# The reciprocal root of seven layer norms: on VectorE, from the number's bits, in place of ScalarE's square root

## The chip, the cores and the metric

The kernel runs on one core of a Trainium2 chip. A core has TensorE (matrix products and transposes, results in PSUM), VectorE, ScalarE (functions from a table that has to be loaded), GpSimd (here it issues gathers) and SyncE (here it issues the other DMAs). Each engine works through its own list of instructions in order; they meet at semaphores. The metric is the time of one execution in microseconds, and the time of a kernel is the median of its runs.

## The reference, cut to what matters

A batch of 16 sequences of 750x128 goes through five stages. Seven layer norms over 64 channels lie between them:

```
h  = relu(windows(x) . (filt * W_k) + b_k)            # (16, 742, 64)
h += lru(layernorm(h))                                # norm 1: z
h += product_key_attention(layernorm(h))              # norm 2: n1
x1 = layernorm(h)                                     # norm 3
x_ = layernorm(x1, norm1_g, norm1_b)                  # norm 4: xh
x1 += hashed_attention(x_)
y  = layernorm(x1, norm2_g, norm2_b)                  # norm 5
h += x1 + mlp(y)
n2 = layernorm(h)                                     # norm 6: n3
h += layernorm(n2 + mixture_of_experts(n2), gamma, beta)   # norm 7: y

layernorm(x) = (x - mean) / sqrt(var + 1e-5)
```

## The kernel before, in words

One sequence is one step b, 0 to 15. Its 742 tokens lie as 6 tiles of 128 partitions, so a statistic of a norm is a 128x6 array: one number for each token, six numbers in each partition. The work on a sequence has three parts: **stage A** (norms z and n1), the product-key attention's look-up of values, and the **rest** (causal attention, hashed attention, MLP, experts: norms 3 to 7). `pipeline` interleaves them by hand: in turn i of the loop every engine does stage A of sequence i+1 and the rest of sequence i-1, and between them, at named beats, the steps of the look-up of sequence i. A step is made of `exponents` and `add_up` on TensorE (L1178 to L1180, L1192), `shares` on ScalarE (L919, an exponential) and `left_out` on VectorE (L1800). Other work at the beats is the top-k of sequence i+1 on VectorE (`pick`), and `weigh`: ScalarE multiplies 16 gathered rows (L909), VectorE adds them up (L1772). `plan_of` places all of it by a table of beats and costs; the table and the plan are the same before and after. The loop runs over turns 1 to 14; turns 0 and 15 are written out, and so are stage A of sequence 0 ahead of them and the rest of sequence 15 behind them, which run with nothing beside them.

`norm` on VectorE is the same seven times: sum (L1507), times -1/64 (L1509), subtract the mean (L1511), square (L1513), sum (L1515), and L1517 makes var + eps. Then it waits for ScalarE: `take_root` stands at the beat of each norm in ScalarE's list and writes the square root (L845). VectorE takes its reciprocal (L1519) and multiplies (L1521). The buffer is `lnv` in stage A and `ln2` in the rest (`ln` in the profile): rows 0 to 3 hold the mean, the variance, the root, and the reciprocal.

Where the norms stand: z at a1, n1 at a7, norms 3 and 4 one behind the other at l0, norm 5 at n0 (written to `tmp`), norm 6 at n2 and n3 (`n2`; `n` in the profile), norm 7 at y0. Behind all but the last two things follow at once: TensorE transposes the result (L1085), and ScalarE copies the transposes from PSUM (L838, L840). Norm 7 leads to the stored result, and behind it in VectorE's list comes what is left of the top-k.

The square root and the exponential are in different tables, and so is the logarithm. The compiler puts a table load (ACT_TABLE_LOAD) before an activation whose table is not in place; it stands in ScalarE's list ahead of the activation and its wait.

Of the kernel before, what the change touches and what calls it, by code (L numbers as in the profile page):

```python
# [8 lines left out]
ALU = mybir.AluOpType  # L9
# [4 lines left out]
I32 = mybir.dt.int32  # L14
# [18 lines left out]
ROUND = 12582912.0  # L33
TWO_PI = 2.0 * math.pi


# [132 lines left out]
def audio_tower(nc, x, filt, w_k, b_k, wi_t, bi, wo_t, bo, lru_log, wqpk_t, keys_t, wq, kv_rows, kv_chunks, wo_pk,  # L169
# [21 lines left out]
    with ExitStack() as ctx:  # L191
# [274 lines left out]

        std = [sem("std0", 1), sem("std1", 1), sem("std2", 5)]
        root = [sem("root0", 1), sem("root1", 1), sem("root2", 5)]

        vec_a, vec_t = sem("vec_a", STEPS["vec_a"]), sem("vec_t", STEPS["vec_t"])  # L470
# [358 lines left out]
        def _(act):  # L829
# [11 lines left out]

            def take_root(i, buf, b, n):

                act.wait_ge(std[i], at(std[i], b, n))
                a.activation(buf[:, 2, :], buf[:, 1, :], ACT.Sqrt).then_inc(root[i], 1)  # L845

            def stage_a(b, beat):
                copy_turned(x_turned, xt_ready, xt, P, b)
                beat("a0")
                act.wait_ge(conv_done, after(conv_done, b))  # L850
                a.activation(h0[:, :, :].rearrange("p t c -> p (t c)"), bank(SUMB, NT * C), ACT.Relu
                             ).then_inc(h0_ready, 1)
                if is_first(b):

                    act.wait_ge(set_vec, SET_VEC)
                    a.activation(sin_t, sin_t, ACT.Sin, scale=6.2831845).then_inc(set_act, 1)
                    a.activation(cos_t, cos_t, ACT.Sin, scale=6.2831845).then_inc(set_act, 1)
                beat("a1")
                take_root(0, lnv, b, 1)
                beat("a2")  # L860
                copy_turned(z_turned, zt_ready, zt, C, b)
                beat("a3")
                beat("a4")
                beat("a5")
                beat("a6")
                beat("a7")
                take_root(1, lnv, b, 1)
                beat("a8")

                if not is_first(b):  # L870
                    act.wait_ge(a_stored, after(a_stored, b - 1))
                copy_turned(n1_turned, n1t_ready, n1t, C, b)
                beat("a9")
# [110 lines left out]
            def lsh(b, beat):  # L984
                beat("l0")
                take_root(2, ln2, b, 1)
                take_root(2, ln2, b, 2)
                copy_turned(lt_turned, lt_ready, lt, C, b, 0)
                beat("l1")
                beat("l2")  # L990
                act.wait_ge(lq_done, after(lq_done, b))
                a.activation(lqt[0:C, :].rearrange("c (g n) -> c g n", g=2),
                             ps[0:C, 0:1024].rearrange("c (g n) -> c g n", g=2)[:, :, 0:HALF],
                             ACT.Copy, scale=DH_LSH ** -0.5).then_inc(lqt_ready, 1)
                beat("l3")
                act.wait_ge(rp_turned, after(rp_turned, b))
                a.activation(rpt[:, :], bank(MISC, M_LSH, C + 1), ACT.Copy).then_inc(rpt_ready, 1)
                a.activation(rpt4[:, :, :], bank(MISC, M_LSH, C).unsqueeze(1).to_broadcast([C, 4, M_LSH]), ACT.Copy
                             ).then_inc(rpt_ready, 1)
                beat("l4")  # L1000
                for t in range(NT):
                    beat(f"m{t}")
                    act.wait_ge(lmax_ready, at(lmax_ready, b, t + 1))
                    a.activation(lp, lp, ACT.Exp).then_inc(lexp_ready, 1)
                    act.wait_ge(lp_turned, at(lp_turned, b, t + 1))
                    a.activation(probt[:, 0:2 * P], bank(0, 2 * P), ACT.Copy).then_inc(lpt_ready, 1)

            def mlp(b, beat):
                beat("n0")
                take_root(2, ln2, b, 3)  # L1010
                copy_turned(lt_turned, lt_ready, lt, C, b, 2)
                beat("n1")
                for f in range(2):
                    act.wait_ge(fc1_done, at(fc1_done, b, f + 1))
                    a.activation(hidden[:, f, :].rearrange("p (g n) -> p g n", g=2),
                                 ps[:, 1024 * f:1024 * (1 + f)].rearrange("p (g n) -> p g n", g=2)[:, :, 0:HALF],
                                 ACT.Gelu, bias=fc1b_c[:, f:f + 1]).then_inc(hid_ready, 1)
                beat("n2")
                beat("n3")
                take_root(2, ln2, b, 4)  # L1020

            def experts(b, beat):
# [13 lines left out]
                beat("y0")  # L1036
                take_root(2, ln2, b, 5)
                beat("y1")
# [371 lines left out]
        def _(dve):  # L1410
# [93 lines left out]

            def norm(st, x_in, xo, sq, buf, i, n, b):

# [9 lines left out]
                dve.wait_ge(st.sem, st.now())  # L1516
                TS(buf[:, 1, :], buf[:, 1, :], 1.0 / C, EPS, ALU.mult, ALU.add).then_inc(std[i], 1)  # L1517
                dve.wait_ge(root[i], at(root[i], b, n))
                vv.reciprocal(buf[:, 3, :], buf[:, 2, :]).then_inc(st.sem, st.up())  # L1519
                dve.wait_ge(st.sem, st.now())  # L1520
                return TT(xo, xo, buf[:, 3, :].unsqueeze(2).to_broadcast([P, NT, C]), ALU.mult)  # L1521

            def stage_a(b, beat):
# [7 lines left out]
                vv.memset(zt[C:C + 1, :], 1.0).then_inc(vec_a, va.up())  # L1531
                norm(va, h0[:, :, :], z[:, :, :], sq, lnv, 0, 1, b).then_inc(z_ready, 1)
                beat("a2")
# [40 lines left out]
                dve.wait_ge(h1_ready, after(h1_ready, b))  # L1574
                norm(va, h1a[:, :, :], z[:, :, :], sq, lnv, 1, 1, b).then_inc(n1_ready, 1)
                beat("a8")
# [265 lines left out]
            def lsh(b, beat):  # L1842
                beat("l0")
                vv.memset(lqt[C:C + 1, :], 1.0).then_inc(vec_c, vc.up())
                dve.wait_ge(ffn_added, after(ffn_added, b))
                norm(vc, h1c[:, :, :], n2[:, :, :], sq2[:, :, :], ln2, 2, 1, b).then_inc(vec_c, vc.up())
                dve.wait_ge(vec_c, vc.now())
                norm(vc, n2[:, :, :], xh[:, :, 0:C], sq2[:, :, :], ln2, 2, 2, b).then_inc(vec_c, vc.up())
                dve.wait_ge(vec_c, vc.now())
# [69 lines left out]
            def mlp(b, beat):  # L1919
# [3 lines left out]
                dve.wait_ge(vec_c, vc.now())  # L1923
                norm(vc, n2[:, :, :], tmp[:, :, :], sq2[:, :, :], ln2, 2, 3, b).then_inc(vec_c, vc.up())
                dve.wait_ge(vec_c, vc.now())
# [10 lines left out]
                dve.wait_ge(vec_c, vc.now())  # L1936
                norm(vc, h1c[:, :, :], n2[:, :, :], sq2[:, :, :], ln2, 2, 4, b).then_inc(n3_ready, 1)
                beat("n3")

            def experts(b, beat):  # L1940
# [48 lines left out]
                dve.wait_ge(eb_added, after(eb_added, b))  # L1989
                norm(vc, moe[:, :, :], tmp[:, :, :], sq2[:, :, :], ln2, 2, 5, b).then_inc(vec_c, vc.up())  # L1990
                dve.wait_ge(vec_c, vc.now())
# [22 lines left out]

STEPS = dict(vec_a=26, vec_t=6 * TILE_STEPS, vec_c=121)
SET_POOL = 32
# [52 lines left out]
```

## Time and profile before

| | us |
|---|---|
| median of 3 runs | 15127.03 |
| lowest and highest | 15119.02, 15144.69 |
| the profiled execution | 15143.4 |
| its span, first to last instruction | 15141.8 |
| mean granted TensorE clock | 0.80 |
| table loads on ScalarE | 413 |
| roots on ScalarE, reciprocals L1519 | 112 each |

The profile is of one execution of its own, 16.4 us above the median of the runs, so a sum is made against its 15143.4 and then carried over. Times in a timeline are microseconds from the start of the span. "Idle before" in a row is how long that engine did nothing before the instruction, and the arrow names the instruction of another engine that ended it.

### The profile page before, as it was taken

The page shows a single profiled execution, that of the slowest core. Times are in us where ns is not written, and L with a number is a line of the kernel's source. Part 1 is how long each engine was busy: PE and PEld are TensorE (multiplying, and loading weights), DVE is VectorE, ACT ScalarE, POOL GpSimd, SP SyncE. Part 2 cuts the span into 40 slices and gives each one's busy share as a digit, 9 for nine tenths or more (in the row PEclk, how much of TensorE's full clock was granted, in tenths as well). Part 3 has the DMA queues.
Part 4 walks back from the last instruction along what each step waited for, and adds up shares of the span by engine and source line. Part 5 has one row for each costly group of instructions (what it writes and reads, how often), then busy time and mean ns, then how long its engine had stood idle before and what let it go on. Part 6 is the DMA issues. An engine that isn't in the chain of part 4 may idle for free.

```text
span 15141.8 us, 197770 instructions
## 1 busy us (share of the span) xinstructions
PE 10997.5 (73%) x51504; PEld 7162.4 (47%) x51504; DVE 8103.0 (54%) x28967; ACT 6097.7 (40%) x15040; POOL 6332.0 (42%) x6180
## 2 busy tenths in 40 slices
PE   2667768677676867768677686877768677686878
PEld 2434545445444544445445454544445444454555
DVE  7555555555555564555555555554555555555332
ACT  1334434344343444434344343443434344343432
POOL 2464434344343444434344343443434444344420
PEclk7778878788787878878788787887878788787875
DMA  0333323232232322323233232322323223232310
GB/s 19 99 98 88 84 68 95 63 88 79 77 88 65 90 75 77 87 71 91 66 88 83 69 96 62 88 79 78 87 68 89 75 79 85 73 90 78 100 54 6
DMA packets 628322, 1170.82 MB, mean 77 GB/s; under 512 B 224705, under 2 KB 258146, under 8 KB 626090
## 3 DMA queue, kind: packets, MB, share of 16 engines
q1 hardware_dynamic: 430522, 753.93, 16.8%
q0 software_dynamic: 196608, 403.05, 10.7%
q8 instruction: 497, 8.14, 0.2%
q14 instruction: 695, 5.69, 0.1%
HBM read 1133.11 MB, written 23.09 MB: 76 GB/s over the span
## 4 chain that ended last, share of the span: by engine, by line
PE 55%; ACT 16%; DVE 14%; issue 13%; SPq 1%; DMA 1%; DVEq 0%; POOL 0%; ACTq 0%; POOLq 0%
PE ps L1192 14%; ACT ring L909 11%; PE ps L1245 5%; PE ps L1178 4%; PE ps L1180 4%; PE ps L1179 4%; PE ps L1149 3%; PE ps L1257 3%; PE ps L1267 2%; PE ps L1382 2%; PE ps L1247 2%; PE ps L1097 2%; PE ps L1368 2%; PE ps L1133 1%; ACT pp L966 1%
## 5 line engine op out<-in xcount | busy, mean ns | idle before, releaser
L817 POOL DMA_INDIRECT ring<-in_kv_rows,row_i x6144 | 6305.9, 1026 | 8258.3 <-DVE kv L1772 6259.9
L1192 PE MATMUL ps<-share,chunk 128*128 128x384 f32 (+1 forms) x8192 | 3739.7, 542 | 997.7 <-ACT share L919 997.5
L919 ACT ACTIVATE share<-ps 128x384 f32<-128x384 f32 (+1 forms) x4096 | 1918.7, 478 | 3598.4 <-PE ps L1180 3582.3
L1772 DVE TENSOR_REDUCE kv<-ring 128x128 f32<-128x2048 f32 x384 | 1388.6, 3616 | 2436.6 <-ACT ring L909 2436.6
L1192 PEld LDWEIGHTS ps<-share,chunk 128*128 128x128 f32 x8192 | 1628.7, 218 | 1465.3 <-issue 1078.4
L909 ACT ACTIVATE ring<-ring,row_w 128x128 f32<-128x128 f32 x6144 | 1831.0, 389 | 0.0
L1178 PE MATMUL ps<-upper,pair_of 128*128 128x384 f16 (+1 forms) x4096 | 1474.8, 360 | 153.5 <-DVE out_of L1800 153.3
L1179 PE MATMUL ps<-lower,pair_of 128*128 128x384 f16 (+1 forms) x4096 | 1472.3, 359 | 0.0
L1180 PE MATMUL ps<-out_of,barred 128*128 128x384 f16 (+1 forms) x4096 | 1465.8, 358 | 0.0
L1817 DVE TENSOR_REDUCE nmax<-ps 128x1 f32<-128x128 f32 (+5 forms) x768 | 478.0, 622 | 1562.2 <-PE ps L1247 1561.4
L1800 DVE TENSOR_TENSOR out_of<-rank,bar 128x716 f16<-128x716 f16 (+1 forms) x2048 | 1078.5, 537 | 57.8 <-DMA rank<-rank_scratch 52.6
L1257 PE MATMUL ps<-ident,pp 128*128 128x128 f32 x2688 | 506.5, 313 | 704.2 <-ACT pp L966 426.5
L1245 PE MATMUL ps<-kt,qt 64*128 64x256 f32 (+3 forms) x2048 | 935.3, 563 | 4.1 <-ACT qt L958 4.1
L1267 PEld LDWEIGHTS ps<-v,pp 128*128 128x128 f32 x5376 | 766.4, 203 | 203.9 <-issue 31.8
L1257 PEld LDWEIGHTS ps<-ident,pp 128*128 128x128 f32 x2688 | 370.2, 161 | 901.7 <-issue 816.2
L1178 PEld LDWEIGHTS ps<-upper,pair_of 128*128 128x128 f16 x4096 | 475.5, 116 | 665.2 <-issue 344.7
L966 ACT ACTIVATE pp<-ps,nmax 128x128 f32<-128x128 f32 (+5 forms) x768 | 482.4, 628 | 720.4 <-DVE nmax L1817 719.6
L974 ACT ACTIVATE pp<-ps 128x128 f32<-128x128 f32 (+5 forms) x768 | 417.1, 543 | 840.6 <-PE ps L1257 840.0
L1179 PEld LDWEIGHTS ps<-lower,pair_of 128*128 128x128 f16 x4096 | 440.9, 108 | 606.1 <-issue 579.7
L1267 PE MATMUL ps<-v,pp 128*128 128x64 f32 x5376 | 723.3, 277 | 3.8 <-ACT pp L974 3.8
L1180 PEld LDWEIGHTS ps<-out_of,barred 128*128 128x128 f16 x4096 | 444.7, 109 | 326.2 <-issue 68.4
L1382 PE MATMUL ps<-v,pp 128*128 128x64 f32 x3072 | 450.8, 306 | 203.0 <-DVE tmp L1977 203.0
(337 smaller groups left out, 14543.9 us busy)
## 6 DMA issues: line engine op xcount, KB each, us to landing
rank<-rank_scratch SPq DMA_DIRECT2D x2048, 192.0 KB
chunk<-in_kv_chunks SPq DMA_DIRECT2D x1024, 256.0 KB
ring<-in_kv_rows,row_i POOLq DMA_INDIRECT x6144
bar<-bar_scratch SPq DMA_DIRECT2D x256, 48.0 KB
pp<-turn_scratch SPq DMA_DIRECT2D x16, 768.0 KB, 4.2
kt<-in_w_aug SPq DMA_DIRECT2D x16, 520.0 KB
v<-in_w_t SPq DMA_DIRECT2D x16, 512.0 KB
bar_scratch<-codes SPq DMA_DIRECT2D x96, 64.0 KB
```

Of the source, the lines that this page charges most:

```text
L817: g.indirect_dma_start(ring[:, slot, r, :], None, kv_rows, bass.IndirectOffsetOnAxis(ap=row_i[:, t, k:k + 1], axis=0)).then_inc(gathered[s ...
L909: last = a.activation(ring[:, slot, k, :], ring[:, slot, k, :], ACT.Copy, scale=row_w[:, t, h * TOPK + k:h * TOPK + k + 1])
L919: a.activation(share[q % 2][:, 0:w], bank(EXPO + q % 2, w), ACT.Exp, scale=1.0 / SCALE).then_inc(share_ready, 1)
L1178: mm(o, pair_of[:, c, :], upper[u % 2][:, 0:w], start=True, stop=False)
L1179: mm(o, pair_of[:, c, :], lower[u % 2][:, 0:w], start=False, stop=False)
L1180: mm(o, barred[:, :], out_of[q // STEP % MBUF][:, q % STEP, 0:w], start=False, stop=True).then_inc(z_done, 1)
L1192: last = mm(bank(ACC, w), chunk[q // GROUP % 2][:, q % GROUP, :], share[q % 2][:, 0:w], start=(c == 0), stop=(c == CHUNKS - 1))
L1245: mm(bank(SCORES, c1 - c0, P, c0), qt[r:r + C, g, :], kt[r:r + C, g, c0:c1], start=True, stop=False, skip_group_check=True)
L1257: last = turned(bank(MISC, P, P, j * P), prob[:, j * P:(j + 1) * P], ident[:, :])
L1267: last = mm(bank(SUMB, C, P, h * C), probt[:, j * P:(j + 1) * P], v[:, j, h, :], start=(j == 0), stop=(j == i))
L1772: vv.tensor_reduce(kv[:, t, :, h, :], ring[:, slot, :, :].rearrange("p r (k c) -> p k c r", k=2), AX.X, ALU.add).then_inc(ring_free[slot], 1)
L1800: TT(out_of[s % MBUF][:, :, 0:w], rank[g % 2][:, k:k + STEP, 0:w], bar[u % 2][:, 0:w].unsqueeze(1).to_broadcast([P, STEP, w]), ALU.is_le). ...
```

## The change

The square root leaves ScalarE, with its two families of semaphores (`std`, `root`), and so does the reciprocal of VectorE. In their place `one_over_root` works on the 128x6 statistics: it shifts the bits of the variance right by one, subtracts them from 0x5F3759DF, and improves this guess by four Newton steps r <- r (1.5 - 0.5 v r r), three instructions each. All fourteen are on VectorE, each waits for the one before. The counts of the step semaphores grow with them: 14 x 2 for stage A, 14 x 5 for the rest.

```diff
+ROOT_GUESS, ROOT_STEPS = 0x5F3759DF, 4
...
-            def take_root(i, buf, b, n):
-
-                act.wait_ge(std[i], at(std[i], b, n))
-                a.activation(buf[:, 2, :], buf[:, 1, :], ACT.Sqrt).then_inc(root[i], 1)
...
-                take_root(0, lnv, b, 1)
...
-                take_root(1, lnv, b, 1)
...
-                take_root(2, ln2, b, 1)
-                take_root(2, ln2, b, 2)
...
+            def one_over_root(st, buf):
+
+                var, guess, root = buf[:, 1, :], buf[:, 2, :], buf[:, 3, :]
+                TS(guess.bitcast(I32), var.bitcast(I32), 1, None, ALU.arith_shift_right).then_inc(st.sem, st.up())
+                dve.wait_ge(st.sem, st.now())
+                TS(root.bitcast(I32), guess.bitcast(I32), -1, ROOT_GUESS, ALU.mult, ALU.add).then_inc(st.sem, st.up())
+                for _ in range(ROOT_STEPS):
+                    dve.wait_ge(st.sem, st.now())
+                    TT(guess, root, root, ALU.mult).then_inc(st.sem, st.up())
+                    dve.wait_ge(st.sem, st.now())
+                    STT(out=guess, in0=guess, scalar=-0.5, in1=var, op0=ALU.mult, op1=ALU.mult
+                        ).then_inc(st.sem, st.up())
+                    dve.wait_ge(st.sem, st.now())
+                    STT(out=root, in0=guess, scalar=1.5, in1=root, op0=ALU.add, op1=ALU.mult).then_inc(st.sem, st.up())
...
-                TS(buf[:, 1, :], buf[:, 1, :], 1.0 / C, EPS, ALU.mult, ALU.add).then_inc(std[i], 1)
-                dve.wait_ge(root[i], at(root[i], b, n))
-                vv.reciprocal(buf[:, 3, :], buf[:, 2, :]).then_inc(st.sem, st.up())
+                TS(buf[:, 1, :], buf[:, 1, :], 1.0 / C, EPS, ALU.mult, ALU.add).then_inc(st.sem, st.up())
+                dve.wait_ge(st.sem, st.now())
+                one_over_root(st, buf)
                 dve.wait_ge(st.sem, st.now())
                 return TT(xo, xo, buf[:, 3, :].unsqueeze(2).to_broadcast([P, NT, C]), ALU.mult)
```

The lists of TensorE, GpSimd and SyncE keep their order. On ScalarE, at norm z in the loop (beats a1 and a2), the list held the following; `share` is the exponential of a step, `xt` gets the transposes of z:

```order
L909 ACTIVATE ring<-ring,row_w 128x128 x16
L845 ACT_TABLE_LOAD
L845 ACTIVATE lnv<-lnv 128x6
L917 REGISTER_ALU
L919 ACT_TABLE_LOAD
L919 ACTIVATE share<-ps 128x384
L917 REGISTER_ALU
L919 ACTIVATE share<-ps 128x384
L838 ACTIVATE xt<-ps 64x512
```

and now (the same statements have other line numbers in the changed file):

```order
L900 ACTIVATE ring<-ring,row_w 128x128 x16
L908 REGISTER_ALU
L910 ACTIVATE share<-ps 128x384
L908 REGISTER_ALU
L910 ACTIVATE share<-ps 128x384
L836 ACTIVATE xt<-ps 64x512
```

The share follows the weighing directly: the root and both table loads around it are gone. On ScalarE at norm 6 (beat n3, before the experts), before:

```order
L909 ACTIVATE ring<-ring,row_w 128x128 x16
L844 REGISTER_ALU
L845 ACT_TABLE_LOAD
L845 ACTIVATE ln<-ln 128x6
L838 ACTIVATE lt<-ps 64x512
L840 ACTIVATE lt<-ps 64x256
L917 REGISTER_ALU
L919 ACT_TABLE_LOAD
L919 ACTIVATE share<-ps 128x358
```

and now:

```order
L900 ACTIVATE ring<-ring,row_w 128x128 x16
L836 ACTIVATE lt<-ps 64x512
L838 ACTIVATE lt<-ps 64x256
L908 REGISTER_ALU
L910 ACTIVATE share<-ps 128x358
```

The copies of the transposes now stand directly behind the weighing. On VectorE, in norm z of the loop, the list before, from the variance on:

```order
L1515 TENSOR_REDUCE lnv<-wide 128x6
L1517 TENSOR_SCALAR lnv<-lnv 128x6
L1519 RECIPROCAL lnv<-lnv 128x6
L1521 TENSOR_TENSOR z<-z,lnv 128x384
```

and the first links of what stands there now; the last three repeat three more times before the multiply:

```order
L1516 TENSOR_REDUCE lnv<-wide 128x6
L1518 TENSOR_SCALAR lnv<-lnv 128x6
L1494 TENSOR_SCALAR lnv<-lnv 128x6
L1496 TENSOR_SCALAR lnv<-lnv 128x6
L1499 TENSOR_TENSOR lnv<-lnv 128x6
L1501 SCALAR_TENSOR_TENSOR lnv<-lnv 128x6
L1504 SCALAR_TENSOR_TENSOR lnv<-lnv 128x6
```

One reciprocal has become fourteen instructions. Over a turn of the loop ScalarE's list held 26 table loads and holds 14; with the parts that are written out, an execution had 413 and has 227.

## Rows read from the trace of the kernel before

**Rows 1.** The page, first part: busy time of each engine, share, instructions.

```profile
PE 10997.5 (73%) x51504; PEld 7162.4 (47%) x51504; DVE 8103.0 (54%) x28967; ACT 6097.7 (40%) x15040; POOL 6332.0 (42%) x6180
```

**Rows 2.** The page, fourth part: the chain that ended last, by engine.

```profile
PE 55%; ACT 16%; DVE 14%; issue 13%; SPq 1%; DMA 1%; DVEq 0%; POOL 0%; ACTq 0%; POOLq 0%
```

**Rows 3.** The view of waits: waiter, awaited, us in total, times, longest.

```profile
PE ps L1085 <- DVE xh L1852: 138.5, 16, 10.1
...
DVE ln L1519 <- ACT ln L845: 113.6, 80, 6.4
```

**Rows 4.** Groups of ScalarE's instructions: busy us, mean ns | idle before.

```profile
L845 ACT ACT_TABLE_LOAD x95 | 121.9, 1283 | 1.8
```

**Rows 5.** Timeline, norm z of one turn: start, us, engine, line, what [idle before].

```profile
6641.66 0.17 DVE L1517 TENSOR_SCALAR lnv<-lnv 128x6 f32<-128x6 f32 x1
6641.86 0.21 ACT L845 ACTIVATE lnv<-lnv 128x6 f32<-128x6 f32 x1 [6.07 <-DVE lnv L1517]
...
6642.33 0.56 DVE L1521 TENSOR_TENSOR z<-z,lnv 128x384 f32<-128x384 f32 x1
```

**Rows 6.** Timeline, VectorE, small dependent instructions at the start; then groups by shape.

```profile
27.35 0.16 DVE L1439 SCALAR_TENSOR_TENSOR small<-small,logs 128x3 f32<-128x3 f32 x1
27.54 0.16 DVE L1441 SCALAR_TENSOR_TENSOR small<-small 128x3 f32<-128x3 f32 x1
27.74 0.17 DVE L1443 TENSOR_SCALAR small<-small 128x3 f32<-128x3 f32 x1
...
L1517 DVE TENSOR_SCALAR ln<-ln 128x6 f32<-128x6 f32 x80 | 15.2, 190 | 2.8
...
L1960 DVE TENSOR_TENSOR gw<-gw 128x6 f32<-128x6 f32 x16 | 2.6, 166 | 0.5
```

**Rows 7.** Timeline, TensorE, behind norm z of the same turn.

```profile
6644.02 1.62 PE L1192 MATMUL ps<-share,chunk 128*128 128x384 f32 x2 [11.85 <-ACT share L919]
...
6645.43 1.49 PE L1085 MATMUL ps<-ident,z 128*64 128x128 f32 x6
```

**Rows 8.** Timeline, norm n1 of the same turn, three engines.

```profile
6680.62 0.24 DVE L1517 TENSOR_SCALAR lnv<-lnv 128x6 f32<-128x6 f32 x1
...
6681.14 1.28 ACT L845 ACT_TABLE_LOAD   x1
...
6682.43 0.21 ACT L845 ACTIVATE lnv<-lnv 128x6 f32<-128x6 f32 x1
...
6684.59 0.88 PE L1192 MATMUL ps<-share,chunk 128*128 128x384 f32 x2 [1.17 <-ACT share L919]
...
6685.31 0.82 PE L1085 MATMUL ps<-ident,z 128*64 128x128 f32 x6
```

**Rows 9.** Timeline, TensorE, behind the norms at l0 and at n0.

```profile
7222.00 1.46 PE L1085 MATMUL ps<-ident,xh 128*64 128x128 f32 x6 [8.77 <-DVE xh L1852]
...
7290.59 1.46 PE L1085 MATMUL ps<-ident,tmp 128*64 128x128 f32 x6 [6.10 <-DVE tmp L1928]
```

**Rows 10.** Timeline, norm n3 of the same turn.

```profile
7311.16 0.17 DVE L1517 TENSOR_SCALAR ln<-ln 128x6 f32<-128x6 f32 x1
7311.40 4.77 ACT L909 ACTIVATE ring<-ring,row_w 128x128 f32<-128x128 f32 x16
...
7318.65 1.46 PE L1085 MATMUL ps<-ident,n 128*64 128x128 f32 x6 [6.46 <-DVE n L1521]
...
7319.72 0.59 ACT L838 ACTIVATE lt<-ps 64x512 f32<-64x512 f32 x1 [2.03 <-PE ps L1085]
```

**Rows 11.** Behind norm y: VectorE in a stretch (us, busy, clock, DMA); TensorE's timeline.

```profile
7460.00:7492.00 32.00, 30.06 (x123) 0.50 0.12 31
...
7486.82 0.37 PE L1140 MATMUL ps<-ident,tops 128*8 128x128 f32 x1 [23.82 <-DVE tops L1717]
```

**Rows 12.** Timeline, VectorE, the first norm of all, with nothing beside it.

```profile
70.39 0.19 DVE L1519 RECIPROCAL lnv<-lnv 128x6 f32<-128x6 f32 x1 [0.69 <-ACT lnv L845]
```

**Rows 13.** A stretch behind n3: us, TensorE busy (instructions), granted clock, DMA, GB/s.

```profile
7318.65:7323.10 4.45, 4.45 (x15) 0.50 0.00 0
```

More of the change, by code:

```diff
@@ L465, in audio_tower @@
         out_stored = sem("out_stored", 32)
-        std = [sem("std0", 1), sem("std1", 1), sem("std2", 5)]
-        root = [sem("root0", 1), sem("root1", 1), sem("root2", 5)]
         vec_a, vec_t = sem("vec_a", STEPS["vec_a"]), sem("vec_t", STEPS["vec_t"])
@@ L1009, in mlp @@
                 beat("n0")
-                take_root(2, ln2, b, 3)
                 copy_turned(lt_turned, lt_ready, lt, C, b, 2)
@@ L1019, in mlp @@
                 beat("n3")
-                take_root(2, ln2, b, 4)
             def experts(b, beat):
@@ L1036, in experts @@
                 beat("y0")
-                take_root(2, ln2, b, 5)
                 beat("y1")
@@ L1503, in _, with norm @@
             vc = Steps(vec_c, STEPS["vec_c"])
-            def norm(st, x_in, xo, sq, buf, i, n, b):
+            def one_over_root(st, buf):
[11 more added lines that the diff above has]
+                    STT(out=root, in0=guess, scalar=1.5, in1=root, op0=ALU.add, op1=ALU.mult).then_inc(st.sem, st.up())
+            def norm(st, x_in, xo, sq, buf):
                 vv.tensor_reduce(buf[:, 0, :], x_in, AX.X, ALU.add).then_inc(st.sem, st.up())
@@ L1531, in stage_a @@
                 vv.memset(zt[C:C + 1, :], 1.0).then_inc(vec_a, va.up())
-                norm(va, h0[:, :, :], z[:, :, :], sq, lnv, 0, 1, b).then_inc(z_ready, 1)
+                norm(va, h0[:, :, :], z[:, :, :], sq, lnv).then_inc(z_ready, 1)
                 beat("a2")
@@ L1574, in stage_a @@
                 dve.wait_ge(h1_ready, after(h1_ready, b))
-                norm(va, h1a[:, :, :], z[:, :, :], sq, lnv, 1, 1, b).then_inc(n1_ready, 1)
+                norm(va, h1a[:, :, :], z[:, :, :], sq, lnv).then_inc(n1_ready, 1)
                 beat("a8")
@@ L1845, in lsh @@
                 dve.wait_ge(ffn_added, after(ffn_added, b))
-                norm(vc, h1c[:, :, :], n2[:, :, :], sq2[:, :, :], ln2, 2, 1, b).then_inc(vec_c, vc.up())
+                norm(vc, h1c[:, :, :], n2[:, :, :], sq2[:, :, :], ln2).then_inc(vec_c, vc.up())
                 dve.wait_ge(vec_c, vc.now())
-                norm(vc, n2[:, :, :], xh[:, :, 0:C], sq2[:, :, :], ln2, 2, 2, b).then_inc(vec_c, vc.up())
+                norm(vc, n2[:, :, :], xh[:, :, 0:C], sq2[:, :, :], ln2).then_inc(vec_c, vc.up())
                 dve.wait_ge(vec_c, vc.now())
@@ L1923, in mlp @@
                 dve.wait_ge(vec_c, vc.now())
-                norm(vc, n2[:, :, :], tmp[:, :, :], sq2[:, :, :], ln2, 2, 3, b).then_inc(vec_c, vc.up())
+                norm(vc, n2[:, :, :], tmp[:, :, :], sq2[:, :, :], ln2).then_inc(vec_c, vc.up())
                 dve.wait_ge(vec_c, vc.now())
@@ L1936, in mlp @@
                 dve.wait_ge(vec_c, vc.now())
-                norm(vc, h1c[:, :, :], n2[:, :, :], sq2[:, :, :], ln2, 2, 4, b).then_inc(n3_ready, 1)
+                norm(vc, h1c[:, :, :], n2[:, :, :], sq2[:, :, :], ln2).then_inc(n3_ready, 1)
                 beat("n3")
@@ L1989, in experts @@
                 dve.wait_ge(eb_added, after(eb_added, b))
-                norm(vc, moe[:, :, :], tmp[:, :, :], sq2[:, :, :], ln2, 2, 5, b).then_inc(vec_c, vc.up())
+                norm(vc, moe[:, :, :], tmp[:, :, :], sq2[:, :, :], ln2).then_inc(vec_c, vc.up())
                 dve.wait_ge(vec_c, vc.now())
@@ L2013 @@
 TILE_STEPS = 151
-STEPS = dict(vec_a=26, vec_t=6 * TILE_STEPS, vec_c=121)
+STEPS = dict(vec_a=54, vec_t=6 * TILE_STEPS, vec_c=191)
 SET_POOL = 32
```

## The prediction, made before the changed kernel was run

> **What bounds the kernel now.** I read the page's first part first [rows 1]: no engine is full. TensorE is busy for 73% of the span, VectorE for 54%, ScalarE for 40%. The chain that ended last [rows 2] says what that means: 55% of it is TensorE, 16% ScalarE, 14% VectorE. The kernel is a hand-written interleaving of two batches, each engine working through its own list in order, and TensorE sets the pace except where its list reaches an instruction whose operand another engine has not made. So the question is not how busy an engine gets but who waits for a norm, and how long. The view of waits answers it [rows 3]: TensorE's transposes behind the norm that makes `xh` waited 138.5 us in all, 16 times and up to 10.1 us each. Such a wait is as long as VectorE's own chain of instructions, with nothing beside it. The same view shows the handshake that goes: in the 80 norms of the rest, VectorE waited 113.6 us for the root.
>
> The norms stand alike in every turn of the loop, so one turn (about 919 us) is priced in detail and multiplied. Batches 1 to 15 run stage A inside a turn and batches 0 to 14 run the rest inside one: 15 times each. Batch 0's stage A and batch 15's rest have nothing beside them.
>
> **What the change removes.** Per norm one square root on ScalarE, one reciprocal on VectorE, and two semaphore hops. From the end of the variance instruction to the start of the closing multiply this took 6642.33 - (6641.66 + 0.17) = 0.50 us where ScalarE had its table in place and nothing else to do [rows 5]. It also removes table loads: 26 stand in a turn of the old program and 14 in the new one, and over the whole program 413 become 227. The load is 1283 ns each time [rows 4], so ScalarE does 186 x 1.283 = 239 us less. Of the removed loads in a turn six stood before a root, five before the exponential after it, one before the exponential of the top scores. Most of that is time in which ScalarE would be idle: after the load it still waited for VectorE (6.07 us before the root of z [rows 5]). Where it did not, the price is counted below.
>
> The Trainium skill (ScalarE: Activation LUTs, What ACT_TABLE_LOAD costs) gives the load 1283 ns too, and a drain of some 1380 ns for every switch, 2.66 us together; by that, an estimate from that page, ScalarE would be relieved of 186 x 2.66 = 495 us. The trace does not agree with the drain: the root behind a load that starts at 6681.14 starts at 6682.43 [rows 8].
>
> **What the change adds.** Fourteen VectorE instructions on 128x6, each waiting for the one before: two tensor-scalars on integers, then four times one tensor-tensor and two scalar-tensor-tensors. The trace has exactly such chains on 128x3 [rows 6]: starts at 27.35, 27.54, 27.74, so 0.20 us a link, of which 0.16 to 0.17 is the instruction. On 128x6 a tensor-tensor takes 166 ns, hardly more, but the mean of L1517, 190 ns where single ones take 170, shows that such an instruction is sometimes drawn out. I take 0.205 a link: 14 x 0.205 + 0.03 = 2.90 us from the variance to the multiply, where 0.50 stood. The integer form of the tensor-scalar is not in the trace of before. Below it is bounded by the 0.20 link, above by a drawn-out L1517, 0.24 us [rows 8], plus 0.04: 14 links at that 0.28 would be 3.95 us. I take the low end, since every row of this shape but the drawn-out ones is there. A norm alone therefore gets **2.40 us longer**, VectorE has some 112 x (14 x 0.166 - 0.191) = 239 us more to do, and ScalarE's 239 us of loads have gone to the engine that the others wait for.
>
> The Trainium skill has a rule against this change (VectorE: DVE Perf Modes, The TRN2 errata: a fixed latency for each instruction, so that many small tiles pay it each time). Its formula, (N + 151)/0.96 ns, gives 164 ns for six elements, and an estimate of 14 x 0.164 = 2.3 us from that page alone; the rows agree in the duration (166 ns), and add the 0.035 to 0.04 us between links that the formula leaves out.
>
> **Norm by norm, in one turn.**
> - z (stage A). TensorE's transposes of z started at 6645.43, right behind an accumulation at 6644.02 that had waited 11.85 us for a share [rows 7]: ScalarE held the exponential of that share back because the root stood ahead of it in its list. With the root gone that share is made early. The transposes then wait for z alone: 6641.83 + 2.90 + 0.56 + 0.04 = 6645.33. The 2.40 us are paid by the wait that goes: **0**. If this cover were not there, it would be +2.4.
> - n1 (stage A). The root stood behind a table load, and the next share behind a second one, so that TensorE waited 1.17 us for the share [rows 8]. After: the variance ends at 6680.86, z is ready at 6680.86 + 2.90 + 0.56 = 6684.3, and the accumulation is no longer late. The transposes can start at about 6684.6 and not 6685.31: **-0.7**.
> - the two at l0. Nothing covers them: TensorE waited 8.77 us for `xh` [rows 9], through both norms. 2 x 2.40 = **+4.8**.
> - n0. TensorE waited 6.10 us for `tmp` [rows 9]: **+2.4**.
> - n3. Here ScalarE was in the middle of weighing sixteen rows (7311.40, 4.77 us), then loaded the table, then took the root; TensorE waited 6.46 us in all [rows 10]. After: 7311.16 + 0.17 + 2.90 + 0.56 = 7314.8, so the transposes start 3.8 us earlier than 7318.65. What is late next is the copy of their result on ScalarE: it stood at 7319.72, 1.07 us behind the transposes, and now can't start before the weighing ends at 7316.17. So **-3.55**.
> - y. Nobody on TensorE waits for this norm itself, but VectorE is behind with the next batch's top-k: between 7460 and 7492 it was busy for 30.06 of 32 us, and TensorE waited 23.82 us for `tops` [rows 11]. Whatever VectorE gets there moves the end of the turn, and with it the stores of the codes, the next loads of ranks and of x: **+2.4**. The store of the result is queued on SyncE behind the same norm, and it is earlier than those codes, so it adds nothing.
>
> Sum of a turn: 0 - 0.7 + 4.8 + 2.4 - 3.55 + 2.4 = +5.35 us; 15 of each: **+80 us**. Alone at the start, the first norm's reciprocal waited 0.69 us and not 0.28 [rows 12], 0.91 from variance to multiply; the second had 0.50: 2.0 + 2.4 = +4.4. Alone at the end, five norms, all on the chain: +12. In all +97 us. The profiled run took 15143.4 us (its span 15141.8), so it would be 15240; it lies 16.4 above the median of the three runs, 15127.0. From the median: **15224 us**, 0.64% slower.
>
> **The rivals.**
> - Dearer links. If the integer instructions, or VectorE beside GpSimd's gathers, take the upper bound, a norm costs 3.45 us more and not 2.40. In a turn z is then no longer covered in full (+1.05) and the other six get 1.05 each, less what n3 has to spare (0.25): 7.1 us more; with start and end 15 x 7.1 + 7 x 1.05 = +114: **15338**. A drawn-out mean (0.23 a link, +0.35 a norm) gives, counted so, 15224 + 36 = **15260**. For: L1517's mean. Against: the 0.20 links.
> - Cover that I don't see, and the clock. In the stretch behind n3, from 7318.65 to 7323.10, TensorE's clock was granted at 0.50, its 1.2 GHz, while it was busy throughout [rows 13], after a wait of 6.46 us. A wait of only some 2.7 us there may leave it at 2.4 GHz; those 4.45 us would then be 2.2 us shorter in every turn. With that, and if y's part finds slack in the top-k of half the turns (1.2), a turn costs 3.4 less: 15 x 3.4 = 51, **15173**. With all of y's part hidden too (2.4): 15 x 4.6 = 69, **15155**, within 0.2% of before. Against: such a shorter wait is gained once in a turn, and the wait at l0 gets longer by more.
> - On the other side, faster: ScalarE's list. TensorE waited 11.85 us a turn for a share that was held back behind z's root. If the instructions behind that share could run during the norm, the wait would go for good; 15 x 11.85 = 178 us less, and 97 - 178 = -81: **15046**. The point that decides is what follows the share in TensorE's list: rows 7 show the transposes of z right behind it, which need the norm, so almost nothing can move up.
> - That the change doesn't do what it says: the table loads could stay, for other functions' sake. The new program's list for ScalarE excludes it: 14 in a turn.
>
> **How the numbers follow.** Forecast 15224, from some 15190 to 15265: 0.65. Dearer links, up to and over 15300: 0.13. Clock and hidden y, around 15155 to 15175: 0.15, of which 0.10 is within 0.2% of before. Faster by ScalarE's list: 0.07. A measurement of this kernel can tell about 0.2% (30 us) from no change. Slower by more than that 0.83, within it 0.10, faster 0.07. The range leaves out the faster case and the top of the dearer one: 15150 to 15300.
>
> **What would show it.** In the changed profile: 14 instructions of about 165 ns for each norm, links of 0.20; 227 table loads, none at a root; TensorE's wait for `xh` near 8.8 + 4.8 = 13.6 us, for `tmp` near 8.5, for `n` near 2.7 and no longer 6.5; no wait of 11.85 us for a share in front of z's transposes, but one of the same length for z itself; a turn of about 924 us for 919. It is wrong if links are over 0.23, if the wait for `tops` does not grow while y's norm does, or if n3's transposes start no earlier than before.

## The result, and the profile after

| | before | after |
|---|---|---|
| median of 4 runs, us | 15123.03 | 15233.24 |
| lowest and highest | 15116.33, 15144.69 | 15218.26, 15264.72 |
| the profiled execution | 15143.4 | 15221.92 |
| its span | 15141.8 | 15220.4 |

The changed kernel is slower: the ratio is 1.0071, with a 95% interval from 1.0059 to 1.0083. The forecast was 15224, within 15150 to 15300. The medians differ by 110 us and the two profiled executions by 78.5; the forecast said 97.

The page of the changed kernel, first part (busy time of each engine) and fourth part (the chain that ended last), to be read against [rows 1] and [rows 2]:

```profile
PE 10939.2 (72%) x51504; PEld 7138.2 (47%) x51504; DVE 8345.0 (55%) x30423; ACT 5838.5 (38%) x14742; POOL 6337.9 (42%) x6180
...
PE 53%; DVE 17%; ACT 15%; issue 13%; SPq 1%; DMA 1%; DVEq 0%; POOL 0%; ACTq 0%; POOLq 0%
```

VectorE has 8345.0 - 8103.0 = 242 us more to do (239 were forecast), ScalarE 6097.7 - 5838.5 = 259 less. In the chain VectorE has gained three points and ScalarE and TensorE have lost them.

The timeline of VectorE in norm z of turn 7, the norm of [rows 5] (start, us, engine, line, what [idle before]):

```profile
6672.20 0.17 DVE L1518 TENSOR_SCALAR lnv<-lnv 128x6 f32<-128x6 f32 x1
6672.40 0.17 DVE L1494 TENSOR_SCALAR lnv<-lnv 128x6 int32<-128x6 int32 x1
6672.61 0.17 DVE L1496 TENSOR_SCALAR lnv<-lnv 128x6 int32<-128x6 int32 x1
6672.81 0.17 DVE L1499 TENSOR_TENSOR lnv<-lnv 128x6 f32<-128x6 f32 x1
...
6674.41 0.17 DVE L1504 SCALAR_TENSOR_TENSOR lnv<-lnv 128x6 f32<-128x6 f32 x1
...
6674.87 0.17 DVE L1499 TENSOR_TENSOR lnv<-lnv 128x6 f32<-128x6 f32 x1 [0.30 <-DVE lnv L1504]
...
6675.47 0.56 DVE L1522 TENSOR_TENSOR z<-z,lnv 128x384 f32<-128x384 f32 x1
```

The links are 0.20 us from start to start, in the integer instructions too: the starts are at 72.20, 72.40, 72.61, 72.81. One link of the chain, the one into the fourth Newton step, takes 0.46; more on it at the end. From the start of the variance to the start of the multiply this norm takes 3.27 us, where it took 0.67 in [rows 5].

The timeline of TensorE and ScalarE at four places of turn 7, in order of time (start, us, engine, line, what [idle before]):

```profile
7256.48 0.82 PE L1071 MATMUL ps<-ident,xh 128*64 128x128 f32 x3 [13.34 <-DVE xh L1853]
...
7325.23 1.46 PE L1071 MATMUL ps<-ident,tmp 128*64 128x128 f32 x6 [8.71 <-DVE tmp L1929]
...
7346.01 4.76 ACT L900 ACTIVATE ring<-ring,row_w 128x128 f32<-128x128 f32 x16
...
7349.49 1.46 PE L1071 MATMUL ps<-ident,n 128*64 128x128 f32 x6 [2.69 <-DVE n L1522]
...
7350.68 0.58 ACT L836 ACTIVATE lt<-ps 64x512 f32<-64x512 f32 x1
...
7520.83 0.37 PE L1126 MATMUL ps<-ident,tops 128*8 128x128 f32 x1 [26.23 <-DVE tops L1718]
```

Against [rows 9] TensorE waits 13.34 us for `xh` and not 8.77 (13.6 were forecast), 8.71 for `tmp` and not 6.10 (8.5). Against [rows 10] it waits 2.69 for `n` and not 6.46 (2.7), and the copy on ScalarE starts right behind the weighing, as the forecast had it. Against [rows 11] it waits 26.23 for `tops` and not 23.82: 2.41 us, the whole of y's norm.

At z TensorE's wait has changed its name, not gone. The changed kernel, TensorE, same turn:

```profile
6676.18 1.46 PE L1071 MATMUL ps<-ident,z 128*64 128x128 f32 x6 [9.03 <-DVE z L1522]
```

In [rows 7] it waited 11.85 us for a share; now it waits 2.31 us for that share, adds it up from 6665.53 on, and then waits 9.03 us for z. The view of waits of the whole program (waiter, awaited, us in total, times, longest):

```profile
PE ps L1178 <- ACT share L910: 851.1, 372, 7.1
```

Before, the same row had 997.5 us in 387 waits.

The table loads of ScalarE, whose counts add up to 227, none of them at a root any more (line, count, busy us, mean ns | idle before):

```profile
L878 ACT ACT_TABLE_LOAD x96 | 123.2, 1283 | 1.7
L910 ACT ACT_TABLE_LOAD x64 | 82.1, 1283 | 1.1
L957 ACT ACT_TABLE_LOAD x42 | 53.9, 1283 | 0.7
L1003 ACT ACT_TABLE_LOAD x16 | 20.5, 1283 | 0.3
L875 ACT ACT_TABLE_LOAD x6 | 7.7, 1283 | 0.1
```

### The profile page after: what moved, and what is told of

Its sections match the earlier page's. It is cut to its first block, busy times and chain, and to the rows that moved or that the text cites. A ratio compares the mean times of both kernels' runs of the same rounds, so it can differ in the third digit from the quotient of the medians.

```text
span 15220.4 us, 200160 instructions
## 1 busy us (share of the span) xinstructions
PE 10939.2 (72%) x51504; PEld 7138.2 (47%) x51504; DVE 8345.0 (55%) x30423; ACT 5838.5 (38%) x14742; POOL 6337.9 (42%) x6180
## 4 chain that ended last, share of the span: by engine, by line
PE 53%; DVE 17%; ACT 15%; issue 13%; SPq 1%; DMA 1%; DVEq 0%; POOL 0%; ACTq 0%; POOLq 0%
PE ps L1178 13%; ACT ring L900 11%; PE ps L1231 5%; PE ps L1164 4%; PE ps L1166 4%; PE ps L1165 4%; PE ps L1135 3%; PE ps L1243 3%; PE ps L1253 2%; PE ps L1368 2%; PE ps L1233 2%; PE ps L1083 2%; PE ps L1354 2%; PE ps L1119 1%; ACT pp L957 1%
```

## A turn, taken apart

Every kernel here gives VectorE the same order of norms and top scores, so the distance between two of its instructions can be compared from kernel to kernel. I took the starts of each norm's subtraction and multiply and of each first instruction that writes the top scores, in turns 1 to 13, and averaged what each stretch gained over the kernel before (one profile of each kernel, us for a turn):

| stretch | after | z alone | z again | before again |
|---|---|---|---|---|
| z and n1, to the top scores behind n1 | -0.75 | -0.62 | -0.57 | +0.20 |
| top-k, to norm 3 | -0.73 | +0.81 | +0.62 | -0.44 |
| the two at l0 | +4.77 | +0.20 | +0.22 | 0.00 |
| to norm 5 | -0.82 | -0.30 | -0.17 | -0.01 |
| n0 | +2.59 | 0.00 | 0.00 | 0.00 |
| to norm 6 | +0.26 | -0.05 | -0.04 | 0.00 |
| n3, through its multiply | -3.77 | 0.00 | 0.00 | 0.00 |
| behind n3, to norm 7 | -0.26 | +0.63 | +0.74 | 0.00 |
| y, to the last top scores | +2.44 | -0.04 | -0.03 | -0.01 |
| to the next z | +0.89 | +1.43 | +2.42 | +0.14 |
| turn | +4.62 | +2.06 | +3.19 | -0.12 |

The columns beside the first belong to runs told below. The sums of 13 turns, from norm z to norm z, in the view of stretches (us, TensorE busy; mean busy in one), first of the kernel before, then of the changed one:

```profile
sum 11939.49, PE 8769.71; mean PE 674.59
```

```profile
sum 11999.57, PE 8721.37; mean PE 670.87
```

Divided by 13, a turn went from 918.4 to 923.0 us. Of the stretches that hold a norm (z and n1, l0, n0, n3, y) the sum is -0.75 + 4.77 + 2.59 - 3.77 + 2.44 = +5.28 us, of the others -0.66. At the multiply of the second norm, ahead of turn 0, the changed kernel is 4.0 us later (4.4 forecast), the five norms at the end add 11.7 (12 forecast), and what is left of the 78.5 lies between: 62.8, where 80 were forecast. That the profiles differ by less than the medians is in part chance: the profiled run of before is 20 us over its median, that of after 11 below.

## Experiments

All ratios are to the kernel before, in runs on the same chip. That kernel's median was 15134.69 us (17 runs) beside the first three experiments and z alone, 15133.3 (15 runs) beside the variants with three and eight steps, the mixed one with three and the unread roots, 15141.58 (12 runs) beside the last ones. The changed kernel was not run beside its variants (three steps, eight steps, unread roots): a difference to it is given from the medians, and beside it the one by the two ratios, and the two differ by up to 18 us. Each place needs the same two lines changed; at n3, for example:

```diff
-                take_root(2, ln2, b, 4)
...
-                norm(vc, h1c[:, :, :], n2[:, :, :], sq2[:, :, :], ln2, 2, 4, b).then_inc(n3_ready, 1)
+                norm(vc, h1c[:, :, :], n2[:, :, :], sq2[:, :, :], ln2, 2, None, b).then_inc(n3_ready, 1)
```

`None` selects `one_over_root`; all other norms keep ScalarE's root.

**Only n3 on VectorE.**

> Kernel before, with the root of norm 6 (n3) alone on VectorE (four Newton steps); the other six norms keep ScalarE's square root. Theory 'place by place' (a norm counts by who waits at its place): the root no longer stands behind the weighing of sixteen rows and a table load, the transposes start 3.8 us earlier and the copy of their result 3.55 us: 15 x -3.55, and +2.4 for the last sequence, which runs alone: -51 us, ratio 0.9966. Rival 'work on VectorE costs everywhere': 16 x +2.4 = +38 us, ratio 1.0025. Rival 'the gain of n3 is given back by the next wait': within 0.1% of before.

Measured: 15069.17 us (15058.75 to 15079.03), 0.9955 [0.9941, 0.9969]. At the place itself a turn got 3.51 us shorter. So this norm gains by the change, and it is the one whose root stood behind other work on ScalarE. It gains 3.51 and not the 3.77 of the changed kernel, since one of its links here takes 0.45 us (see the end). In the profile a turn is 4.87 us shorter; the other 1.4 lie in stretches that the edit does not touch, of which the top-k alone gets 1.66 shorter.

**Only the two at l0.**

> Kernel before, with the roots of the two norms at l0 alone on VectorE. Place by place: nothing covers them, 16 x 4.8 = +77 us, ratio 1.0051; TensorE's wait for xh grows from 8.8 to 13.5 us. Rival 'the loss is made good before the turn ends': under +30 us.

Measured: 15217.63 (15199.23 to 15226.49), 1.0051 [1.0037, 1.0064]: the expected ratio. The place costs 4.94 us a turn, and TensorE's 16 waits for `xh` add up to 217.7 us, 13.6 each, as expected. These two norms alone cost 83 us, where all seven together cost 110. That the time came out so exactly is in part luck: in the profile a turn is 7.1 us longer, 2.2 of it outside the place, and the kernel reaches turn 1 9.7 us earlier than before.

**Only y.** The question was whether the top-k behind it hides the norm.

> Kernel before, with the root of norm 7 (y) alone on VectorE. Place by place: VectorE's top-k behind it is what the end of the turn waits for, so 16 x 2.4 = +38 us, ratio 1.0025. Rival 'hidden': nobody on TensorE waits for this norm itself, so only the last sequence pays, +2 us, ratio 1.0002.

Measured: 15169.57 (15150.97 to 15206.04), 1.0027 [1.0015, 1.0038]. Not hidden. The waits of TensorE for the top scores, before and with this edit:

```profile
PE ps L1140 <- DVE tops L1717: 567.8, 22, 34.8
```

```profile
PE ps L1140 <- DVE tops L1737: 602.0, 22, 34.5
```

(602.0 - 567.8) / 15 = 2.28 us a turn; by stretches the place costs 2.46.

**Only z.**

> Kernel before, with the root of norm z alone on VectorE. Place by place: the longer norm is paid by the share that no longer stands behind the root in ScalarE's list; 15 x 0.2 + 2 = +5 us, ratio 1.0003, and the wait of 11.85 us for a share in front of z's transposes turns into one of some 9.8 us for z. Rival 'no cover': 16 x 2.6 = +42 us, ratio 1.0028. Rival 'ScalarE's list held much else up': -100 us or more, ratio 0.993 or below.

Measured: 15166.27 (15160.17 to 15182.23), 1.0023 [1.0014, 1.0032]. By the time, my expectation fell and the rival stands: z on VectorE costs 32 us, about what an uncovered norm would. The table above says otherwise: through z and n1 the turn is 0.62 us shorter than before. Most of the 32 us appears elsewhere, in the top-k, behind n3 and behind y. To settle it I took second profiles of this kernel and of the one before.

> The kernel before, unchanged, for a second profile of it. Between the first profile of it and that of the kernel with only norm z on VectorE, a turn differs by +2.1 us, and by place: -0.6 from norm z to the top scores behind n1, +1.1 between the multiply of n3 and the next top scores, +1.4 between the last top scores and the next norm z, where the time at the lower TensorE clock differs by +3.4 and +1.6 us too. If the clock's pattern belongs to the kernel (theory), this second profile agrees with the first within 0.3 us a turn in each of these stretches. If it is scatter between executions (rival), those two stretches differ from the first profile by 0.5 to 1.5 us a turn, in either direction.

> Before, with only norm z's root on VectorE, four steps, once more, for a second profile. Theory (the clock's pattern belongs to the kernel): behind n3 +1.1 us a turn and behind y +1.4 again, -0.6 at norm z, turn +2.1 against before. Rival (scatter between executions): the two stretches move by over 0.5 us between the two profiles of this kernel. Rival (the norm itself costs it): the stretch from norm z to the top scores behind n1 is longer than before by 1 us or more, not shorter.

The second profile of before (15137.13 us) repeats the first to 0.00 us a turn behind n3 and to 0.14 behind y; in the top-k it moves by 0.44. The second of z alone (15180.65) has the same -0.57 at z and n1, and again +0.74 and +2.42 in the two stretches, which are not its own. Behind n3 the pattern belongs to the kernel. Behind y its sign does and its size (1.43, then 2.42) does not, so "within 0.3" was too much to ask there.

What happens behind n3 shows in three slices of 8 us from the multiply of n3 on, in turn 6 (stretch, us, TensorE busy (instructions), granted clock, DMA share, GB/s): before, then before again, then z alone, then z again.

```profile
6399.65:6407.65 8.00, 7.29 (x31) 0.66 0.03 8
6407.65:6415.65 8.00, 7.22 (x71) 0.79 0.22 59
6415.65:6423.65 8.00, 8.00 (x41) 1.00 0.70 186
```

```profile
6393.47:6401.47 8.00, 7.29 (x31) 0.66 0.03 8
6401.47:6409.47 8.00, 7.22 (x71) 0.79 0.23 56
6409.47:6417.47 8.00, 8.00 (x41) 1.00 0.72 186
```

```profile
6408.81:6416.81 8.00, 7.29 (x31) 0.67 0.03 8
6416.81:6424.81 8.00, 6.45 (x71) 0.97 0.23 59
6424.81:6432.81 8.00, 8.00 (x21) 0.60 0.51 123
```

```profile
6406.34:6414.34 8.00, 7.29 (x31) 0.67 0.03 8
6414.34:6422.34 8.00, 6.43 (x71) 0.97 0.23 58
6422.34:6430.34 8.00, 8.00 (x21) 0.60 0.48 122
```

The work of the first two slices is the same. With z on VectorE the second slice runs at 0.97 and not 0.79, so TensorE catches up with its neighbours and waits twice, and the third slice, busy throughout, is granted 0.60 and not 1.00 and holds 21 matmuls where 41 stood. The timeline of TensorE, before:

```profile
6412.12 2.17 PE L1149 MATMUL ps<-by_rank,wide 128*128 128x128 f16 x32
6415.06 1.95 PE L1133 MATMUL ps<-w_sim,n1t 64*128 64x512 f32 x4 [0.78 <-ACT codes L896]
```

and with z alone:

```profile
6421.86 1.19 PE L1149 MATMUL ps<-by_rank,wide 128*128 128x128 f16 x16 [0.77 <-DVE wide L1727]
6423.83 3.20 PE L1133 MATMUL ps<-w_sim,n1t 64*128 64x512 f32 x4 [0.78 <-ACT codes L896]
```

The four matmuls of L1133 are the same instructions: 1.95 us before, 3.20 now, with the clock for the most part at its lower level, 1.2 GHz, behind two waits and not one. This part of the 32 us is not paid where z's norm stands.

But z has a price of its own too, which the -0.62 hides, since the stretch through z and n1 is a long one. TensorE starts the transposes of z as long behind the subtraction as before (5.51 us for 5.55, mean of the 13 turns, in both profiles of z alone), so the cover of the norm is there as forecast. The product behind them, however, starts 0.70 us later, and n1's subtraction 0.72 later, in both profiles, where the two of before differ by 0.13. In turn 7, before and then z alone:

```profile
6649.35 2.75 PE L1109 MATMUL ps<-xt,wi_aug 65*128 65x384 f32 x8
```

```profile
6655.98 1.46 PE L1085 MATMUL ps<-ident,z 128*64 128x128 f32 x6 [9.46 <-DVE z L1541]
...
6660.83 2.75 PE L1109 MATMUL ps<-xt,wi_aug 65*128 65x384 f32 x8
```

From the transposes to this product it was 3.92 us (from 6645.43, [rows 7]) and is 4.85. Before, the accumulation of the late share (1.41 us at the lower clock) stood between the wait and the transposes; now the transposes come first behind the wait, and the slice from 8 to 16 us behind z's subtraction, busy throughout in both, is granted 0.91 in place of 1.00. So this loss, also one of clock, stands where the edit does and is z's: 15 x 0.72, some 11 of the 32 us. The other 1.3 of 2.06 us a turn is the sum of -1.3 behind n1's subtraction and +2.7 from the top-k on, none of it at z. How an edit some 680 us earlier sets the clock of the stretch behind n3 is not shown, and the 1.43 of 2.06 us that lie behind y were not followed to their instructions, nor was the -1.3 behind n1.

**Three of the good places together**, z, n1 and n3, with three Newton steps and ScalarE's root at l0, n0 and y.

> Kernel before, with VectorE's root (three Newton steps) at z, n1 and n3, where the root had stood behind other work on ScalarE or had held its list up, and ScalarE's square root at l0, n0 and y, where nothing covers VectorE's links. Place by place: z -0.4, n1 -0.7, n3 -3.55, 15 x -4.65 = -70, and +5 for the sequences that run alone: -65 us, about 15058, ratio 0.9957. Rival 'work on VectorE costs everywhere': 48 x 1.8 = +86 us, ratio 1.0057.

Measured: 15042.74 (15018.13 to 15053.4), 0.9935 [0.9921, 0.9948]: faster than both kernels. Then two neighbours of it. In the first z goes back to ScalarE (its `norm` gets `1` for `None`, and its `take_root` stands again); in the second z stays and only the number of steps is raised:

```diff
-ROOT_GUESS, ROOT_STEPS = 0x5F3759DF, 3
+ROOT_GUESS, ROOT_STEPS = 0x5F3759DF, 4
```

> Before, with the roots of n1 and n3 on VectorE, three steps, and z back on ScalarE: the kernel with z, n1 and n3 on VectorE (15042.7) without z. Theory (z costs nothing at its own place, its +32 us came from the clock elsewhere): z is worth about +-0.6 us a turn, so within 20 us of that kernel, about 15050, ratio to before 0.994. Rival (z on VectorE costs about 2 us a turn wherever): with three steps it would be 1.5, 15 x 1.5 = 22 us faster than that kernel, 15020, ratio 0.9925.

> Before, with the roots of z, n1 and n3 on VectorE and four steps instead of three, so with the arithmetic of the changed kernel. Three links of 0.205 more at each norm: all of it at n3 (15 x 0.62 = 9 us), covered at z and partly at n1: +9 to +20 us over three steps, about 15055, ratio to before 0.9945. If each of the three norms pays in full, +28, 15070.

Without z: 15040.36 (15015.05 to 15058.95), 0.9935 [0.9921, 0.9948]. So z is worth nothing that can be seen in the time. That is what the theory of the cover expected, but the rival's 0.9925 lies within the interval too, and the time does not exclude it. The stretches speak against it: with z on VectorE a turn is only 0.28 us longer, and up to n1's subtraction it is 0.48 shorter (the transposes of z start 0.64 us earlier). With four steps: 15094.41 (15082.19 to 15103.02), 0.9971 [0.9961, 0.9982]. That is 52 us over three steps, and I expected 9 to 20, at most 28. By stretches, through z and n1 a turn gains 0.75 us with four steps and 2.49 with three, through n3 3.76 and 4.36. The difference at z and n1, 1.74, is more than their six links of 0.205 (1.2), since with four steps one link of z takes 0.46 us; behind n3 another 1.5 is lost. Over a turn the profiles differ by 2.2 us. My expectation had z's links hidden, which they can't be: with four steps TensorE waits for z itself, and its transposes start 0.85 us later than with three. It also had nothing in the stretches between; how much of the rest is the clock I can't say.

**The length of the chain**, in the changed kernel:

```diff
-ROOT_GUESS, ROOT_STEPS = 0x5F3759DF, 4
+ROOT_GUESS, ROOT_STEPS = 0x5F3759DF, 3
```

> Changed kernel with three Newton steps for four: three links of 0.205 us fewer in every norm. Place by place: l0 twice, n0 and y get 0.61 us each back, z 0.2, and n1 and n3 nothing, because TensorE's own work and ScalarE's weighing end later there: 15 x 2.6 + 7 x 0.6 = 43 us less than the changed kernel, about 15190, ratio to before 1.0043. Rival 'VectorE's time counts everywhere': 112 x 0.61 = 69 us less, ratio 1.0025.

Measured: 15155.17 (15116.6 to 15199.62), 1.0016 [1.0007, 1.0025]: 78 us under the changed kernel (83 by the ratios). My 43 is too small. The rival's 69, ratio 1.0025, is at the end of the interval and not excluded, but the turns do not show one price for every link: at z and n1 a turn gained 1.11 us, where I had 0.2, at l0 1.12, at y 0.53, and 2.5 in the stretches between (in a profile that lies 39 us below its median). With 8 in the same line:

> Changed kernel with eight Newton steps for four: twelve links or 2.46 us more in every norm, so that every cover is used up. Place by place: z 2.4, n1 2.2, l0 4.9, n0 2.5, n3 2.2, y 2.5, together 16.7 us a turn: 15 x 16.7 + 17 = 268 us more than the changed kernel, about 15500, ratio to before 1.0248. A slope under 200 us would show that some of these places have slack still.

Measured: 15539.02 (15527.32 to 15545.01), 1.0262 [1.0248, 1.0276]: 306 us over the changed kernel (289 by the ratios), and the expected 1.0248 is at the end of the interval. Over 12 x 112 = 1344 links that is 0.228 us each (0.215 by the ratios), but not the price of a link: the places make 16.3 us of a turn, the stretches between them 4.5. In the groups of this kernel the instruction itself is as short as before (line, count | busy us, mean ns | idle before):

```profile
L1501 DVE SCALAR_TENSOR_TENSOR ln<-ln 128x6 f32<-128x6 f32 x640 | 106.3, 166 | 21.8
```

**The loads put back**, to ask whether ScalarE's relief was worth anything: the changed kernel, with square roots of a constant on ScalarE at the seven beats, whose results nobody reads; a root waits only for the one before it on ScalarE itself.

```diff
+            def unread_root(part, b, n):
+                if n > 1 or not is_first(b):
+                    act.wait_ge(unread[part], at(unread[part], b, n - 1))
+                a.activation(ghost[:, part, :], valid[:, :], ACT.Sqrt).then_inc(unread[part], 1)
```

> Changed kernel with ScalarE still taking a square root of a constant at the beats of all seven norms: nobody reads it and it waits for nothing, so the table loads and the short activations come back without the handshake. Place by place: n1's next share is late again (+0.7) and n3's copy stands behind a load and a root (+1.5), 15 x 2.2 = +33 us to the changed kernel, about 15266, ratio to before 1.0093. Rival 'each table load counts in full': 186 x 1.283 = +239 us, ratio 1.0229.

Measured: 15329.86 (15309.55 to 15337.18), 1.0123 [1.0108, 1.0139]: 97 us over the changed kernel (79 by the ratios), well over the 33 expected. The stretch behind n3 alone costs 4.0 us a turn more than in the changed kernel. There ScalarE has to load twice, once for the root and once for the next share (turn 7, ScalarE and TensorE):

```profile
7397.93 1.28 ACT L846 ACT_TABLE_LOAD   x1
7399.23 0.21 ACT L846 ACTIVATE ghost<-valid 128x6 f32<-128x6 f32 x1
...
7400.20 1.28 ACT L920 ACT_TABLE_LOAD   x1
...
7402.11 1.53 PE L1193 MATMUL ps<-share,chunk 128*128 128x358 f32 x2 [0.77 <-ACT share L920]
```

Behind the transposes of n this wait of 0.77 us for the share is what the loads add to TensorE's row. Ahead of them TensorE waited longer too, 3.55 us for n and not 2.69, and in turn 6 the last product ahead of that wait took 0.77 us and not 1.40. The slice behind it, of this kernel and of the changed one, in turn 6 (8 to 16 us behind the multiply of n3):

```profile
6475.77:6483.77 8.00, 8.00 (x42) 0.50 0.20 50
```

```profile
6435.17:6443.17 8.00, 7.22 (x71) 0.79 0.22 57
```

It is busy throughout and granted 0.50 in place of 0.79; 42 matmuls are done where 71 were. The first of the work behind the steps, the same twelve matmuls, takes 2.58 us with the unread roots and 1.41 in the changed kernel:

```profile
6475.01 2.58 PE L1362 MATMUL ps<-gate_aug,lt 65*128 65x16 f32 x12
```

```profile
6433.31 1.41 PE L1347 MATMUL ps<-gate_aug,lt 65*128 65x16 f32 x12
```

The small wait is the price one reads in the waits, the lower clock behind it is larger. Whether one of the two longer waits keeps the clock down, and which, is not shown.

## Why the prediction held, point by point

- **The price of a norm, 2.40 us.** Right. The links of 0.20 to 0.205, the integer ones too (171 ns), fall together with the low end that was chosen; the dearer links (0.28) did not come. Alone at the end the five norms cost 11.7 us, 2.34 each. By the estimate that the prediction took from the Trainium skill (VectorE: DVE Perf Modes, The TRN2 errata) the chain would be 2.3 us. From the end of the variance to the multiply it is 2.86 us and more in these traces (3.03 from start to start, less 0.17), for the most part since the 0.035 us between dependent links is paid fourteen times. The Trainium skill's warning there against many small instructions holds: fourteen of them cost more than the round trip to ScalarE.
- **z, 0, and n1, -0.7.** Right for the starts of the transposes, which the prediction priced: -0.03 us behind z's subtraction in z alone (+0.21 in the changed kernel, whose norm z has the link of 0.46), -0.82 behind n1's. The wait for the share became one for z. What the 0 left out is the clock: the work behind z's transposes runs longer at 1.2 GHz, and n1's subtraction comes 0.7 us later in z alone, 1.0 in the changed kernel. That the stretch through both norms still makes -0.75 is owed to some 0.9 us gained further behind n1, which the prediction did not name.
- **The two at l0, +4.8.** Right: +4.77, and 1.0051 for them alone.
- **n0, +2.4.** +2.59: a link of 0.45 is in this norm too. It was not tried alone.
- **n3, -3.55.** -3.77 at the multiply, and 66 us faster when it stands alone. What came next was the copy behind the weighing, as forecast.
- **y, +2.4.** Right: +2.44, 2.41 on TensorE's wait in turn 7, and 1.0027 for it alone. "Hidden y" fell.
- **Start and end, 4.4 and 12.** 4.0 and 11.7.
- **The clock.** The rival named the 4.45 us behind n3, which a shorter wait might leave at 2.4 GHz. There it is wrong; the same stretch after, against [rows 13]:

```profile
7349.49:7353.94 4.45, 4.45 (x15) 0.50 0.00 0
```

  It is the term that was mis-sized all the same: my sum had nothing for stretches between the norms. Over a turn these (top-k, to norm 5, to norm 6, behind n3, to the next z) make -0.73 - 0.82 + 0.26 - 0.26 + 0.89 = -0.66 us in the changed kernel, small by luck: in z alone they make +2.5, with three steps -3.1, in the unread roots +4.9. The places add up to 5.28 where 5.35 was forecast, so nearly all of the difference to the measured 4.62 is here, and so, by these sums, is a good part of what the variants missed their expectations by (46 to 64 us with the unread roots).
- **The rival on the other side** (the wait of 11.85 us goes for good) fell for the reason given: the transposes of z follow the share, and waited 9.03 us.
- **Table loads.** 227, as forecast. That they cost nothing where ScalarE idles holds for time on ScalarE; with the unread roots they cost 79 to 97 us, some of it through the clock.

## What to carry to other kernels

Moving a small function from one engine to another is decided place by place: what counts is whether the other engine was idle at that point (l0, n0, y: a chain of 14 links of 0.205 us against a round trip of 0.50, a loss of 2.4 us each) or in the middle of something long (n3: a gain of 3.5). Do it only where it gains: here n1 and n3 on VectorE with three steps gave 0.9935 where all seven with four gave 1.0071. And when one edit is worth less than some 0.3%, compare the turn stretch by stretch before believing the sum: part of such a difference can lie hundreds of us away from the edit, and between two executions of one kernel a stretch moved by up to 1 us a turn.

## What the runs showed of the hardware that I had not expected

- A wait of 0.77 us on TensorE stood ahead of 8 us at 1.2 GHz, busy throughout, where the kernel without that wait was granted 0.79 of full speed; a longer wait for n (3.55 us for 2.69) stood ahead of it as well. And a stretch that was granted more (0.97 for 0.79) ended in two waits and a granted 0.60 behind them.
- This pattern repeats to 0.00 us a turn between two executions of the kernel before in the 98 us behind n3, but moves by 0.44 in the top-k, and by 1 us between two of z alone in the stretch behind y.
- One link in a norm took 0.46 us and not 0.20, the one into the fourth Newton step at z (in turn 7) and one within the third step at n0; with three steps neither norm has it. It goes with the program and not with the norm: with n3 alone on VectorE it is in n3, with three steps in all seven norms in n3 too, and z alone has none. The groups of the changed kernel show it as 4.2 us of idle time, 0.30 in each of 14, one in every turn of the loop. Its cause was not tried.

```profile
L1499 DVE TENSOR_TENSOR lnv<-lnv 128x6 f32<-128x6 f32 x128 | 22.5, 176 | 8.1 <-DVE lnv L1504 4.2
...
L1494 DVE TENSOR_SCALAR lnv<-lnv 128x6 int32<-128x6 int32 x32 | 5.5, 171 | 1.1
```
